# Column loads on another queue, statistics tile by tile, and TensorE three groups ahead in the first feed-forward

## The edit

Fifteen column loads are issued by SP ahead of the edge loop and no longer by GpSimd behind it, and GpSimd makes its two masks ahead of its gathers. In the edge loop VectorE takes the statistics of a tile right after it has added the tile's sum; behind the loop GpSimd takes the five inverse roots from them. The normalised rows have two buffers and the transposes two sets of PSUM banks, and TensorE turns a group ahead of the gate product of the one before. In the feed-forward ScalarE copies group 0's outputs, ungated, from PSUM to the tile y0, and VectorE applies the gate from there; TensorE computes the rows of groups 0, 1 and 2 ahead of the first transposes. Some tiles lie elsewhere, and loops over the groups are written out.

```diff
+        nrm_odd = low.anew().take(TG * D, TP).rearrange("p (t d) -> p t d", t=TG)
...
-        WB = mid.take(N)
         w1 = mid.take(KD * H).rearrange("p (k n) -> p k n", k=KD)
         w2 = mid.take(HM * D).rearrange("p (k n) -> p k n", k=HM)
-        wr_rep = mid.take(KD * P).rearrange("p (k n) -> p k n", k=KD)
         b2_rows = mid.take(D, TP)
-        rank_tri = mid.take(TP, TP)
+        y0 = mid.take(TG * D, TP).rearrange("p (t d) -> p t d", t=TG)
+        WB = mid.anew(RING * ROW).take(N)
         low.anew()
         hT = low.take(HM * GN).rearrange("p (m n) -> p m n", m=HM)
         rank_tmp = [low.take(N // 4, TP, U8) for _ in range(2)]
+        wr_rep = low.take(KD * P).rearrange("p (k n) -> p k n", k=KD)
+        rank_tri = low.take(TP, TP)
...
+            def col(dst, name, **kw):
+                sp.dma_start(dst, a[name].rearrange("(m p) -> p m", **kw)).then_inc(ld_small, 16)
+            col(b1_col[:, :], "L0_ffn_b1", p=P)
+            for i, name in enumerate(("L1_gnn_g0", "L1_gnn_b0", "L1_gnn_b1a", "L1_gnn_g1", "L1_gnn_bt1",
+                                      "L1_gnn_b2a", "L1_gnn_g2", "L1_gnn_bt2")):
+                col(gin_col[:, i, :], name, p=P)
+            col(sb1_col[:, :], "L1_ffn_sb1", p=P)
+            col(sb2_col[:, :], "L1_ffn_sb2", p=P)
+            sp.dma_start(eb1_col[:, :], a["L1_ffn_eb1"].rearrange("e p -> p e")).then_inc(ld_small, 16)
+            sp.dma_start(eb2_col[:, :], a["L1_ffn_eb2"].rearrange("(q e) p -> (e p) q", e=2)).then_inc(ld_small, 16)
+            sp.dma_start(wr_col[:, :], a["L0_ffn_wr"].rearrange("(k p) o -> p (k o)", p=P)).then_inc(ld_small, 16)
+            sp.dma_start(br_col[:, :], a["L0_ffn_br"].partition_broadcast(P)).then_inc(ld_small, 16)
...
             sent = pool.alloc_register("sent")
-            with pool.Fori(0, G) as g:
-                ln_root(g, 1)
+            for g in range(G):
+                pool.wait_ge(ln_var, g + (G + 1))
+                ts = slice(g * TG, (g + 1) * TG)
+                pool.tensor_tensor(rstd[:, ts], veps1[:, ts], half[0:TP, 0:TG], ALU.pow).then_inc(ln_rstd, 1)
...
                 nc.vector.tensor_tensor(xt, xt, bank[7][0:TP, 0:D], ALU.add).then_inc(agg_read, 1)
+                dve.wait_ge(agg_read, t + 2)
+                dve.sem_inc(dve_passed, 1)
+                nc.vector.bn_stats(stats[:, 0, :], xt).then_inc(st_ok, 1)
+                dve.wait_ge(st_ok, t + 1)
+                dve.wait_ge(mv_ok, t + 1)
+                dve.sem_inc(dve_passed, 1)
+                nc.vector.bn_aggr(mv[:, 0, :], stats[:, 0, :]).then_inc(aggr_ok, 1)
+                dve.wait_ge(aggr_ok, t + 1)
+                nc.vector.tensor_copy(mv1[:, bass.ds(t, 1), :].rearrange("p a n -> p (a n)"), mv[:, 0, :]).then_inc(mv_ok, 1)
...
-            dve.wait_ge(agg_read, 1 + NT)
-
+            dve.wait_ge(mv_ok, 1 + NT)
+
+            def normalise_rows(g):
+                rows_of = (nrm, nrm_odd)[g % 2]
+                if g == 0:
+                    dve.wait_ge(ln_rstd, 2 * G)
+                if g > 1:
+                    dve.wait_ge(ln_t, g + G)
+                    dve.wait_ge(dve_order, order.at(order.k - 1))
+                for j in range(TG):
+                    t = g * TG + j
+                    nc.vector.tensor_scalar(rows_of[:, j, :], X[:, t, :], means[:, t:t + 1], rstd[:, t:t + 1],
+                                            ALU.subtract, ALU.mult).then_inc(ln_nrm, 1)
+                dve.wait_ge(ln_nrm, g * TG + (NT + TG))
+                xg = X[:, g * TG:(g + 1) * TG, :]
+                return order.step(nc.vector.tensor_tensor(xg, xg, rows_of, ALU.add))
+
+            for g in range(G):
+                ts = slice(g * TG, (g + 1) * TG)
+                nc.vector.tensor_scalar(veps1[:, ts], mv1[:, ts, 1], EPS, None, ALU.add).then_inc(ln_var, 1)
+            link(nc.vector.tensor_copy(means[:, :], mv1[:, :, 0]))
             dve.wait_ge(ld_small, 16 * 15)
             for k in range(KD):
                 nc.vector.tensor_scalar(wr_rep[:, k, :], ones[:, :], wr_col[:, k:k + 1], None, ALU.mult).then_inc(wr_ok, 1)
-
-            def normalise_rows(g):
-
-                ln_apply(g, 1)
-                dve.wait_ge(ln_nrm, g * TG + (NT + TG))
-                xg = X[:, bass.ds(g * TG, TG), :]
-                return order.step(nc.vector.tensor_tensor(xg, xg, nrm, ALU.add))
-
-            ln_stats(0, 1)
-            with dve.Fori(0, G - 1) as g:
-                order.enter(g, LN_STEPS + 1)
-                ln_stats(g + 1, 1)
-                normalise_rows(g)
-            order.leave(G - 1)
-            dve.wait_ge(dve_order, order.at(order.k))
-            x_complete = normalise_rows(G - 1)
+            for g in range(G):
+                x_complete = normalise_rows(g)
...
+                    dve.wait_ge(y0_ok, 2)
                 for j in range(TG):
-                    dve.wait_ge(f2, g * TG + (2 * (j // 2) + 2))
-                    xt = X[:, bass.ds(g * TG + j, 1), :].rearrange("p a d -> p (a d)")
+                    y = y0[:, j, :]
+                    if g:
+                        dve.wait_ge(f2, g * TG + (2 * (j // 2) + 2))
+                        y = bank[4 + 2 * odd + j // 2][0:TP, j % 2 * D:(j % 2 + 1) * D]
+                    xt = X[:, g * TG + j, :]
                     s = order.step(nc.vector.scalar_tensor_tensor(
-                        out=xt, in0=bank[4 + 2 * odd + j // 2][0:TP, j % 2 * D:(j % 2 + 1) * D],
-                        scalar=gate_w[:, bass.ds(g * TG + j, 1)], in1=xt, op0=ALU.mult, op1=ALU.add))
+                        out=xt, in0=y, scalar=gate_w[:, bass.ds(g * TG + j, 1)], in1=xt, op0=ALU.mult, op1=ALU.add))
                 dve.wait_ge(dve_order, s)
-                dve.sem_inc(f2e, TG)
+                if g:
+                    dve.sem_inc(f2e, TG)
...
-            with dve.Fori(0, (G - 1) // 2) as pair_no:
-                order.enter(pair_no, 2 * (2 * TG + LN_STEPS))
-                for odd, g in ((1, pair_no * 2 + 1), (0, pair_no * 2 + 2)):
-                    first_ffn(g, odd)
-                    bn_group(pair_no * 2 + 1 - odd)
-                    layernorm(g, 2)
-            order.leave((G - 1) // 2)
+            for g in range(1, G):
+                first_ffn(g, g % 2)
+                bn_group(g - 1)
+                layernorm(g, 2)
...
+            def take_rows(g):
+                act.wait_ge(ln_t, g + (G + 2))
+                for k in range(KD):
+                    nc.scalar.activation(XT[:, k, g * GN:(g + 1) * GN], bank[4 * (g % 2) + k][:, 0:GN], ACT.Copy).then_inc(ln_ev, 1)
+
+            def take_gates(g):
                 act.wait_ge(wb_mm, g + 1)
-                nc.scalar.activation(WB[:, bass.ds(g * GN, GN)], bank[2][:, 0:GN], ACT.Identity, bias=br_col[:, :]).then_inc(wb_ok, 1)
-            with act.Fori(0, G) as g:
-                act.wait_ge(diag_ok, 1)
+                nc.scalar.activation(WB[:, g * GN:(g + 1) * GN], bank[2][:, 0:GN], ACT.Identity, bias=br_col[:, :]).then_inc(wb_ok, 1)
+
+            take_rows(0)
+            for g in range(1, G):
+                take_rows(g)
+                take_gates(g - 1)
+            take_gates(G - 1)
+            for g in range(G):
+                if g == 0:
+                    act.wait_ge(diag_ok, 1)
+                if g == 1:
+                    for h in range(2):
+                        act.wait_ge(f2, 2 * h + 2)
+                        nc.scalar.activation(y0[:, 2 * h:2 * h + 2, :].rearrange("p j d -> p (j d)"), bank[4 + h][0:TP, :], ACT.Copy).then_inc(y0_ok, 1)
+                        act.wait_ge(y0_ok, h + 1)
+                        act.sem_inc(f2e, 2)
...
+            def turn_rows(g):
+                pe.wait_ge(ln_nrm, g * TG + (NT + TG))
+                if g > 1:
+                    pe.wait_ge(ln_ev, (G + g - 1) * KD)
+                for k in range(KD):
+                    for j in range(TG):
+                        last = nc.tensor.transpose(bank[4 * (g % 2) + k][:, j * TP:(j + 1) * TP],
+                                                   (nrm, nrm_odd)[g % 2][:, j, k * P:(k + 1) * P], ident[0:TP, 0:TP])
+                last.then_inc(ln_t, 1)
+
+            def gate_rows(g):
+                pe.wait_ge(ln_ev, (G + g + 1) * KD)
                 pe.wait_ge(wb_ok, g + 1)
                 for k in range(KD):
-                    last = mm(bank[2][:, 0:GN], wr_rep[:, k, :], XT[:, k, bass.ds(g * GN, GN)], start=(k == 0), stop=(k == KD - 1))
+                    last = mm(bank[2][:, 0:GN], wr_rep[:, k, :], XT[:, k, g * GN:(g + 1) * GN], start=(k == 0), stop=(k == KD - 1))
                 last.then_inc(wb_mm, 1)
+
+            turn_rows(0)
+            for g in range(1, G):
+                turn_rows(g)
+                gate_rows(g - 1)
+            gate_rows(G - 1)
...
-            def hidden_rows(g, pair_no=None):
+            def hidden_rows(g, turned):
                 for m in range(HM):
-                    if m == 2 and pair_no is not None:
```

(76 more changed lines are left out.)

## The program it belongs to

```python
x = x + _L0_gnn_ref(_layernorm(x), src, dst, edge_type_8, ...)   # relational graph layer, 80000 edges
x = x + _L0_ffn_ref(_layernorm(x)[None], ...)[0]                 # routed feed-forward
x = x + _L1_gnn_ref(_layernorm(x), edge_index, ...)              # two rounds of neighbour sums
x = x + _L1_ffn_ref(_layernorm(x)[None], ...)[0]                 # mixture of experts

def _L0_ffn_ref(x, ..., wr, br, w1, b1, w2, b2):
    weights = x @ wr + br
    ...                              # the 1249 rows of the highest weight are selected
    y = gelu(sel @ w1 + b1) @ w2 + b2
    y = y * w_sel[..., None]
    return processed + x             # y in the selected rows, 0 elsewhere, plus the normalised row
```

## The kernel as it stood

| what | us |
|---|---|
| time, median of 3 (1608.79 to 1613.02) | 1611.19 |
| profiled execution, its own time | 1606.15 |
| its span | 1604.5 |
| PE (TensorE) busy | 1343.2 |
| DVE (VectorE) busy | 846.5 |
| POOL (GpSimd) busy | 604.7 |
| ACT (ScalarE) busy | 422.0 |

### One profiled run, no edit

The page is one execution under the profiler, slowest core; times in us unless marked ns, Lnnn a source line. Parts: engine busy times, 40 slices in busy tenths (PEclk is TensorE's granted clock), DMA queues, the critical chain, the costliest instruction groups (busy, mean ns, idle before and its releaser), DMA issues.

```text
span 1604.5 us, 33379 instructions
## 1 busy us (share of the span) xinstructions
PE 1343.2 (84%) x5731; PEld 813.2 (51%) x5732; DVE 846.5 (53%) x2548; ACT 422.0 (26%) x1310; POOL 604.7 (38%) x651
## 2 busy tenths in 40 slices
PE   2778887788898799888986289894999789997998
PEld 1544554455565566556664156563444444445555
DVE  8567665665666566655662579625400330014755
ACT  2412222223233333333332122211100420014432
POOL 3267657777777677656566400000000000000000
PEclk7599999999999999999998699996999999999999
DMA  3434334444444444434345200001000000001000
GB/s 88 134 108 129 103 95 131 131 131 131 130 131 132 117 124 124 120 93 114 102 116 95 64 1 1 1 0 32 0 0 0 0 1 0 0 0 52 14 26 26
DMA packets 44123, 112.13 MB, mean 70 GB/s; under 512 B 11570, under 2 KB 24761, under 8 KB 44013
## 3 DMA queue, kind: packets, MB, share of 16 engines
q0 software_dynamic: 28224, 94.76, 21.9%
q1 hardware_dynamic: 15789, 16.15, 3.5%
HBM read 105.11 MB, written 5.76 MB: 69 GB/s over the span
## 4 chain that ended last, share of the span: by engine, by line
PE 45%; issue 30%; DVE 10%; DMA 4%; DVEq 4%; POOL 2%; ACTq 1%; ACT 1%; POOLq 0%; SPq 0%
PE bank L1572 15%; PE bank L1567 8%; DMA mid<-h_table,slots 4%; PE bank L1598 4%; PE bank L1844 3%; PE bank L1727 3%; DVEq L358 2%; DVE low L910 2%; DVE low L907 2%; PE bank L1717 2%; POOL mid L513 2%; PE bank L1825 1%; PE bank L1648 1%; PE bank L1879 1%; DVE stats L599 1%
## 5 line engine op out<-in xcount | busy, mean ns | idle before, releaser
L513 POOL DMA_INDIRECT mid<-h_table,slots x578 | 554.6, 960 | 279.5 <-ACT slots L1208 154.4
L1572 PE MATMUL bank<-mid,rows 128*100 x1424 | 439.8, 392 | 0.0
L818 DVE TENSOR_SCALAR mid<-rows,low 128x500 bf16<-128x500 uint16 x712 | 262.5, 369 | 262.3 <-PE bank L1567 172.5
L1567 PE MATMUL bank<-mid 128*128 128x500 bf16 x712 | 276.0, 388 | 96.6 <-SPq L409 48.9
L1572 PEld LDWEIGHTS bank<-mid,rows 128*100 128x100 f32 x1424 | 232.5, 172 | 97.0 <-issue 28.0
L1798 PE MATMUL bank<-adj,mid 125*128 (+1 forms) x1200 | 257.2, 376 | 10.4 <-DVE mid L990 9.8
L820 DVE SCALAR_TENSOR_TENSOR rows<-node_no,dst_of,low 128x100 f32 (+1 forms) x712 | 227.4, 319 | 21.2 <-PE bank L1572 6.7
L1208 ACT ACTIVATE slots<-src_of (+1 forms) x578 | 118.2, 205 | 324.4 <-PE bank L1572 246.7
L1798 PEld LDWEIGHTS bank<-adj,mid 125*128 (+1 forms) x1200 | 116.8, 97 | 150.3 <-DVE mid L990 10.1
L1567 PEld LDWEIGHTS bank<-mid 128*128 x712 | 70.3, 99 | 178.5 <-issue 147.9
L496 POOL TENSOR_TENSOR rstd<-veps,half 125x4 f32 (+1 forms) x20 | 20.2, 1010 | 323.4 <-DVE veps L607 323.4
(11 more groups left out here) (295 smaller groups left out, 1464.9 us busy)
## 6 DMA issues: line engine op xcount, KB each, us to landing
mid<-h_table,slots POOLq DMA_INDIRECT x578, 2.9
h_table<-adj SPq DMA_DIRECT2D x5, 560.0 KB
X<-in_x SPq DMA_DIRECT2D x5, 448.0 KB
out_dram<-X SPq DMA_DIRECT2D x5, 448.0 KB
mid<-in_L_ffn_w SPq DMA_DIRECT2D x2, 1024.0 KB
rows<-in_L_gnn_basis SPq DMA_DIRECT2D x1, 1024.0 KB
adj<-in_L_ffn_eW SPq DMA_DIRECT2D x1, 512.0 KB
adj<-in_L_ffn_eb SPq DMA_DIRECT2D x1, 500.0 KB
```

The costliest lines, as they stand in the source:

```text
L513: pool.indirect_dma_start(ring[:, u, :], None, h_table, bass.IndirectOffsetOnAxis(slots[:, u:u + 1], 0)).then_inc(gathered[u], 16)
L818: nc.vector.tensor_scalar(hot_key[:, base + u, :], key_win[:, deep, :], key_of[:, c], None, ALU.is_equal).then_inc(key_hot, 1)
L1567: mm(bank[deep][:, 0:KEYS], ring_bytes[:, bass.ds(at[u] + 4 * D, 2 * P)].bitcast(BF16), hot_key[:, base + u, :], start=new and u == 0, sto ...
L1572: mm(bank[3 + deep][0:BW, 0:D], hot_rel[:, base + u, :], ring_bytes[:, bass.ds(at[u], 4 * D)].bitcast(F32), start=new and u == 0, stop=Tru ...
```

## A guess before measuring

Where the change acts, the prediction took the kernel as bound by short dependent steps between edge loop and first feed-forward, then by TensorE. Terms: 16.6 + 8 + 6 - 2 = 28.6 us less, 1582.6 us; forecast 1582 us, between 1572 and 1595.

## Timing with the edit

Run time went down by 1.5%.

The changed kernel takes 1585.38 us, the median of four runs (1583.20 to 1589.54), against 1610.27 us before (four runs, three of them those of the table ahead): 24.9 us less, a ratio of 0.9847 (95% interval 0.9821 to 0.9872). The traced run of the changed kernel is the slowest of its four and that of before the quickest of its own, so the two traces differ by only 17.0 us of span (1604.5 and 1587.5); sizes are therefore taken from medians wherever a run gives them, and places from the traces.

A forecast was written before the change was run, and what follows sets the result against it.

The forecast's parts named there:

- The loads and the roots: End of the edge loop: loads and masks already done, five roots after the gathers, first normalisation at about 885.3 us, 16.6 us earlier.
- The five groups of rows: From 901.9 us to the flag at 934.4: without each group's statistics and with two buffers, some 8 us less.
- The third group ahead: Between 1004 and 1013 us TensorE waits for group 0's gated rows; running a third group ahead gains 6 us.
- The statistics added to the edge loop: Twenty times about 1 us on VectorE inside the loop, mostly hidden; charged 2 us, SP's loads and ScalarE's copies included.
- The forecast of the slower side: Edge loop: statistics delay hot columns twenty times 1.3 us, SP's issues delay gather reports 11 us; about 1617 us; slower 0.02.

## Looking back

### Why the prediction was right in its total and wrong in two terms

The main cause of the measured 24.9 us: the column loads no longer stand between the edge loop and the first normalisation. Moved to SP and ahead of the loop, with GpSimd's masks, they bring 20.6 us by themselves (1590.01 against 1610.62 us). TensorE's third group ahead adds 9.0 us, and the statistics in the edge loop take 10.1 us back (1585.38 us with them there, 1575.27 us with them behind the loop). Those three make 19.5 us; some 5 us remain for the rest, the normalisation in two buffers without statistics, which was not run alone. The traces agree with that: with the statistics behind the loop the last gate product ends at 909.11 us, with the loads and masks alone at 915.15, 6.0 us later.

- **The loads and the roots (forecast 16.6 us, first normalisation at 885.3 us): right.** With the statistics moved behind the loop the first row is normalised at 885.36 us, against 901.91 before. That GpSimd must first finish its gathers and then give five roots (4.98 us) was the right reading. (With the loads and masks alone one root is enough for group 0, which is normalised from 882.80 us, 19.1 us earlier than before; hence most of the 20.6 us there.) In the changed kernel itself this gain cannot be seen in the trace, since the loop ends later: the first row is normalised at 902.48 us there. The Trainium skill, "Trainium Kernel Development and Optimization", section "Key Constraints", says that issuing transfers from several queues saves only the issuing sequencer's time, as they share the engines that move the data. The traces agree as far as they go: GpSimd's queue was released from about 10 us of issues (880.63 to 890.73 us) and a landing of 5.3 us, both on the path, and SP spent 11.6 us on the same issues (53.7 to 65.4 us), before the first gather at 73.9 us, where nothing waited for them. That the queues share the engines, no run here shows.
- **The five groups of rows, normalised with two buffers and without statistics (forecast 8 us): right.** From the first normalisation to the end of the last gate product it took 32.35 us before (901.91 to 932.32 + 1.94), 23.42 us after and 23.75 us with the statistics behind the loop: 8.6 us less there.
- **The third group ahead (forecast 6 us): the mechanism right, the size too small.** With only two groups ahead of the transposes and all else as changed, the kernel took 9.0 us more. The forecast counted the wait, at 6 us, and not what follows it: TensorE stood for 7.07 us, and the next transposes and matmuls took 2.1 us longer. The eight transposes right behind the wait ran at a granted clock of 0.50 (1.2 GHz). The Trainium skill, "TensorE: Matmul & The Clock Gate", "Part 1: The HAM clock gate", puts it as "the default state is throttled, and activity releases the throttle"; those eight transposes, 1.90 us against 0.86 at a clock of 1.00 without the wait, agree.
- **The statistics added to the edge loop (forecast 2 us, SP's loads and ScalarE's copies included): wrong, and this is the failing step.** "There VectorE waits 172.5 us for TensorE, so most of it is hidden": the sum of VectorE's waits over the whole loop was taken for slack at the place where the statistics stand. They cost 10.1 us. The statistics of a tile are a chain, each link waiting for the one before, and with its waits it keeps VectorE from the next hot column for 1.5 us (2.21 us from the sum to the next column, against 0.72), right where a tile ends. From the first tile's sum to the seventh's, where the gathers set the pace, the traced loop grew by only 1.8 us. In the last thirteen tiles it grew by 13.8 us (327.5 to 341.3), by 4.5 us of idle TensorE and 9.3 us of the same matmuls, which ran at a mean granted clock of 0.95 instead of 0.97. In a second trace with the same loop, that of the kernel with two groups ahead, that stretch grew by 10.9 us. With the statistics behind the loop that stretch took 327.9 us again.

The two mis-sized terms have opposite signs, +3 us of gain and +8 us of cost. With the measured sizes the sum is 16.6 + 8.6 + 9.0 - 10.1 = 24.1 us, close to the measured 24.9; the forecast was 28.6. That its total came within 4 us is in part luck, since the two errors offset each other. The forecast of the slower side, that the statistics hold up the hot columns, named the mechanism that did act, at more than twice its price (26 us for 10.1); its other half, SP's issues delaying the gathers, did not occur.

### What to carry to other kernels

Idle time summed over a loop is not slack at one place in it. Before work goes onto an engine that seems to have room, look at the very stretch where it will stand: who waits next for that engine, how many buffers lie between, and which engine sets the pace there. A chain of short dependent operations can cost its waits as much as its work (here 0.7 and 0.8 us per tile), and the same operations done in bulk, behind the loop and under another engine's tail, were free here (8.1 us of VectorE under GpSimd's last gathers). When loads stand between two stages, move them ahead of the long stage; that was the largest single gain, and the simplest.

### What the runs showed of the hardware that was not expected

Three statistics of 256 columns issued back to back took 1.08 us, and twenty took 6.63 us (0.33 us each), where one alone took 0.43 us. A wait of TensorE of 7.07 us cost 9.2 us, since the work behind it ran slower. And in the edge loop added pauses of 0.55 to 1.07 us at ten tile ends went together with a lower granted clock over hundreds of microseconds, 0.95 instead of 0.97, in both traces that had the same loop. In every trace one scaling on VectorE took 4.45 or 4.46 us instead of 0.41: the one that started within 0.3 us behind a GpSimd operation of 4.36 to 4.53 us, and it ended 0.1 to 0.2 us after that operation. It was the first group's in four kernels and the fourth group's in the two others, wherever GpSimd's operation fell.
